# Mixture stages with gathered tiles: one-hot rows in chunks of eight, the shared units ahead of the slot table, result turns behind input turns

### What is the reference?

```python
def _L1_ffn_ref(x, Wr1, br1, Wr2, br2, Ws1, bs1, Ws2, bs2, We1, be1, We2, be2):
    xf = x.reshape(-1, Cc)                                    # 2048 tokens, 128 channels
    logits = relu(xf @ Wr1 + br1) @ Wr2 + br2
    gates = softmax(logits, axis=-1)                          # 8 experts
    tg, ti = jax.lax.top_k(gates, 2)
    tg = softmax(tg / 2, axis=-1)
    out = silu(xf @ Ws1 + bs1) @ Ws2 + bs2                    # shared expert, 512 hidden
    for e in range(8):
        h = silu(xf @ We1[e] + be1[e]) @ We2[e] + be2[e]
        w = jnp.sum(tg * (ti == e), axis=-1)
        out = out + w[:, None] * h
    return out.reshape(Bb, Tt, Cc)

x = x + 0.5 * _L1_ffn_ref(_layernorm(x, axis=-1), ...)
```

### What was edited?

The one-hot rows are made for eight columns of pairs by one operation (two for the narrow one), with the compared values put into PSUM and broadcast, and signalled four times instead of 32. All four shared units run their up and down products ahead of the table's matmuls; all their remainders are on GpSimd, and all their SiLUs are written twice by ScalarE. The four result turns of the shared units follow the table, and then the loop begins at the first gathered tile. In the loop the result turn of the unit before moves from behind the first chunk to behind the second, after the input turn.

```diff
-POOL_UNITS = 2
+POOL_UNITS = BLOCKS
+OH_CHUNK = 8
...
+        b_p, a_p = [B[5][:, n * PAIRS1:(n + 1) * PAIRS1] for n in range(2)]
+        token_p = B[5][:, 2 * PAIRS1:2 * PAIRS1 + TILES]
...
 # ScalarE
-                for w in range(POOL_UNITS):
+                for w in range(BLOCKS):
                     for c in range(ICH):
                         hidden(w, c)
-                shared(0)
-                act.wait_ge(s["dlt"], n1(s, "dlt", 1))
-                act.activation(e2t[:, :], e2t[:, :], ACT.Tanh, scale=0.25).then_inc(s["tanh"], 1)
-                shared(1)
-                for c in range(ICH):
-                    hidden(2, c)
-                for w in range(2, UNITS1):
-                    if 2 < w <= BLOCKS:
+                    if w > 0:
                         shared(w - 1)
+                    if w == 1:
+                        act.wait_ge(s["dlt"], n1(s, "dlt", 1))
+                        act.activation(e2t[:, :], e2t[:, :], ACT.Tanh, scale=0.25).then_inc(s["tanh"], 1)
+                shared(BLOCKS - 1)
+                inputs(BLOCKS)
+                for w in range(BLOCKS, UNITS1):
                     for c in range(ICH):
-                        if w + 1 < UNITS1:
-                            hidden(w + 1, c)
-                        if c == (3 if w == 2 else 1) and w + 2 < UNITS1:
-                            inputs(w + 2)
+                        hidden(w, c)
+                        if c == 1 and w + 1 < UNITS1:
+                            inputs(w + 1)
...
 # VectorE
-                dve.tensor_copy(b_f[:, :], b_u[:, :])
-                ch.step(dve.tensor_copy(a_f[:, :], a_u[:, :]))
-                for n in range(PAIRS1):
+                dve.tensor_copy(token_p, TOKEN)
+                dve.tensor_copy(a_p, a_u[:, :])
+                ch.step(dve.tensor_copy(b_p, b_u[:, :]))
+                for n in range(0, PAIRS1, OH_CHUNK):
+                    part = slice(n, n + OH_CHUNK)
                     t = n % TILES
-                    dve.tensor_scalar(oh_b[:, n, :], COLS, b_f[:, n:n + 1], None, ALU.is_equal)
-                    dve.tensor_scalar(oh_a[:, n, :], COLS[:, 0:TABLE], a_f[:, n:n + 1], TOKEN[:, t:t + 1], ALU.is_equal, ALU.mult)\
-                       .then_inc(s["oh"], 1)
+                    def each(v, cols):
+                        return v.unsqueeze(2).to_broadcast([P, OH_CHUNK, cols])
+                    def every(v, cols):
+                        return v.unsqueeze(1).to_broadcast([P, OH_CHUNK, cols])
+                    ch.step(dve.tensor_tensor(oh_a[:, part, :], every(COLS[:, 0:TABLE], TABLE), each(a_p[:, part], TABLE), ALU.is_equal))
+                    dve.tensor_tensor(oh_a[:, part, :], oh_a[:, part, :], each(token_p[:, t:t + OH_CHUNK], TABLE), ALU.mult)
+                    dve.tensor_tensor(oh_b[:, part, :], every(COLS, P), each(b_p[:, part], P), ALU.is_equal).then_inc(s["oh"], 1)
...
-                lows(2, None)
-                take(0)
...
-                for w in range(2, UNITS1):
-                    if w - 1 >= BLOCKS:
+                for w in range(BLOCKS):
+                    take(w)
+                inputs(BLOCKS)
+                lows(BLOCKS, lambda: inputs(BLOCKS + 1))
+                for w in range(BLOCKS, UNITS1):
+                    if w > BLOCKS:
                         expert_out(w - 1)
                     def between():
-                        take(w - 1)
-                        if w != 2 and w + 2 < UNITS1:
+                        if w > BLOCKS:
+                            take(w - 1)
+                        if w + 2 < UNITS1:
                             inputs(w + 2)
...
 # TensorE
-                for c in range(ICH):
-                    down(1, c)
+                for w in range(1, BLOCKS):
+                    for c in range(ICH):
+                        if w + 1 < BLOCKS:
+                            up(w + 1, c)
+                        down(w, c)
                 for n in range(PAIRS1):
-                    pe.wait_ge(s["oh"], n1(s, "oh", n + 1))
+                    if n % OH_CHUNK == 0:
+                        pe.wait_ge(s["oh"], n1(s, "oh", n // OH_CHUNK + 1))
                     ins = pe.matmul(table, oh_b[:, n, :], oh_a[:, n, :], start=(n == 0), stop=(n == PAIRS1 - 1),
                                     skip_group_check=True)
                 ins.then_inc(s["table"], 1)
+                for w in range(BLOCKS):
+                    turn(w)
+                pe.wait_ge(split_l, SPLITS)
+                turn_in(BLOCKS)
                 for c in range(ICH):
-                    up(2, c)
-                turn(0)
-                pe.wait_ge(split_l, SPLITS)
-                for w in range(2, UNITS1):
+                    up(BLOCKS, c)
+                    if c == 1:
+                        turn_in(BLOCKS + 1)
+                for w in range(BLOCKS, UNITS1):
                     for c in range(ICH):
                         if w + 1 < UNITS1:
                             up(w + 1, c)
                         down(w, c)
-                        if c == 0:
+                        if c == 1 and w + 2 < UNITS1:
+                            turn_in(w + 2)
+                        if c == 1 and w > BLOCKS:
                             turn(w - 1)
-                        if c == (3 if w == 2 else 1) and w + 2 < UNITS1:
-                            turn_in(w + 2)
                 turn(UNITS1 - 1)
```

More of the change, by code:

```diff
@@ L424, in program @@
             s["pass1"] = {3: 0, 5: 1}.get(half)
-        PER1 = dict(xn_out=64, ones_row=1, h1_ps=4, h1=4, logits=1, shifted=1, ex=1, m=1, ranked=1, oh=PAIRS1, table=1, idx=1,
+        PER1 = dict(xn_out=64, ones_row=1, h1_ps=4, h1=4, logits=1, shifted=1, ex=1, m=1, ranked=1, oh=PAIRS1 // OH_CHUNK, table=1, idx=1,
                     spare=1, dlt=1, tanh=1, up=ICH * UNITS1, silu=ICH * UNITS1, hi=UNITS1 - POOL_UNITS, rest_s=ICH * POOL_UNITS,
@@ L1309, in lows @@
                         low(w, c)
-                        if c == 1 and after is not None:
+                        if c == 1:
                             after()
-                lows(2, None)
-                take(0)
                 dve.wait_ge(s["tanh"], n1(s, "tanh", 1))
@@ L1330, in mixture1 @@
                         between()
-                    if w == 2:
-                        inputs(w + 2)
                 expert_out(UNITS1 - 1)
```

### What did one profiled run look like?

The page is one execution under the profiler, slowest core; times in us unless marked ns, Lnnn a source line. Parts: engine busy times, 40 slices in busy tenths (PEclk is TensorE's granted clock), DMA queues, the critical chain, the costliest instruction groups (busy, mean ns, idle before and its releaser), DMA issues.

```text
span 1282.7 us, 16646 instructions
## 1 busy us (share of the span) xinstructions
PE 1012.6 (79%) x5478; PEld 684.5 (53%) x5478; DVE 792.8 (62%) x1706; ACT 569.1 (44%) x983; POOL 453.3 (35%) x378
## 2 busy tenths in 40 slices
PE   2999998999999995999887689960578757699920
PEld 2466675555555534566675467750366535577720
DVE  5677655566666535777765857743598756566732
ACT  2366642355555443466555257640211114476610
POOL 1155500000000000355553356417398513565235
PEclk8999996899999755999988789995698758799975
DMA  4022300000000020022120145612011110346422
GB/s 129 1 66 80 126 1 1 1 3 2 1 1 1 2 67 1 22 75 68 33 83 25 54 128 146 109 47 53 9 19 19 16 45 2 98 127 137 91 57 65
DMA packets 97721, 64.51 MB, mean 50 GB/s; under 512 B 39888, under 2 KB 82046, under 8 KB 97662
## 3 DMA queue, kind: packets, MB, share of 16 engines
q1 hardware_dynamic: 91774, 51.70, 13.5%
q0 software_dynamic: 5888, 12.07, 6.1%
HBM read 36.74 MB, written 12.06 MB: 38 GB/s over the span
## 4 chain that ended last, share of the span: by engine, by line
PE 48%; DVE 23%; issue 12%; ACT 9%; POOL 5%; DMA 1%; another core or an unknown queue 1%; DVEq 1%; SPq 0%; POOLq 0%
PE banks L1880 6%; DVE normed L1165 5%; ACT hid_high L850 5%; PE banks L1917 4%; PE banks L1578 4%; PE banks L1580 4%; PE banks L1579 4%; POOL y_rows L742 4%; PE banks L2013 3%; PE banks L1845 3%; PE banks L1869 2%; PE banks L1619 2%; PE banks L1695 2%; PE banks L1905 2%; DVE normed L1071 2%
## 5 line engine op out<-in xcount | busy, mean ns | idle before, releaser
L1378 DVE TENSOR_REDUCE mx<-banks 128x1 f32<-128x384 f32 (+3 forms) x256 | 117.7, 488 | 88.7 <-PE banks L1880 88.2
L729 POOL DMA_INDIRECT x_rows<-xn_d,idx_u x120 | 125.8, 1048 | 114.1 <-PE banks L1792 46.8
L947 ACT ACTIVATE wide<-banks 128x1024 f32<-128x1024 f32 (+3 forms) x128 | 90.1, 705 | 122.4 <-PE banks L1905 122.1
L1264 DVE TENSOR_TENSOR hid_low<-hid_full,hid_high 128x512 fp32r<-128x512 f32 x136 | 94.4, 694 | 80.7 <-ACT hid_high L889 67.0
L1168 DVE TENSOR_TENSOR hid_low<-normed,hid_high 120x512 fp32r<-120x512 f32 x96 | 92.0, 958 | 67.0 <-ACT hid_high L850 67.0
L887 ACT ACTIVATE hid_full<-banks,be1c 128x512 f32<-128x512 f32 x96 | 66.9, 697 | 84.1 <-PE banks L1580 57.2
L850 ACT ACTIVATE hid_high<-normed 120x512 fp32r<-120x512 f32 x96 | 60.7, 632 | 87.4 <-DVE normed L1165 87.2
L1880 PE MATMUL banks<-aarena 32*128 32x384 f32 (+3 forms) x256 | 93.2, 404 | 0.0
L742 POOL DMA_INDIRECT y_rows<-y_d,pos_u x64 | 60.6, 947 | 89.7 <-DMA y_d<-y_turned 70.8
L1569 PE MATMUL banks<-consts,normed 128*128 128x128 f32 x96 | 23.0, 408 | 80.4 <-DVE normed L1071 67.2
L1578 PE MATMUL banks<-ei_high,w_high 128*120 (+1 forms) x192 | 80.8, 421 | 5.1 <-DVE ei_low L1145 2.8
(11 more groups left out here) (278 smaller groups left out, 2570.6 us busy)
## 6 DMA issues: line engine op xcount, KB each, us to landing
warena<-in_L_ffn_w_kernel SPq DMA_DIRECT2D x32, 344.0 KB, 3.2
y_d<-y_turned SPq DMA_DIRECT2D x30, 256.0 KB
warena<-in_L_ffn_wo_kernel SPq DMA_DIRECT2D x16, 300.0 KB
spare_uh<-u_high SPq DMA_DIRECT2D x14, 256.0 KB
spare_ul<-u_low SPq DMA_DIRECT2D x14, 256.0 KB
spare_dh<-d_high SPq DMA_DIRECT2D x14, 256.0 KB
spare_dl<-d_low SPq DMA_DIRECT2D x14, 256.0 KB
u<-in_L_ffn_We SPq DMA_DIRECT2D x1, 2048.0 KB
```

Source lines behind the costliest of these rows:

```text
L729: pool.indirect_dma_start(x_t[:, v % 3, k, :], None, xn_d[:, :], bass.IndirectOffsetOnAxis(ap=idx_u[:, 4 * TILE_ORDER[v] + k:4 * TILE_ORDE ...
L1378: ins = dve.tensor_reduce(mx[:, j % 2, qt, r:r + 1], B[g % 2][:, at:at + P * (qt + 1)], AX, ALU.max)
```

### How fast was the old version?

| | |
|---|---|
| median of 3 runs | 1282.57 us (1275.92 to 1286.97) |
| the profiled execution | 1284.54 us, span 1282.7 us, mean granted TensorE clock 0.861 |
| busy in the span | PE 1012.6, DVE 792.8, ACT 569.1, POOL 453.3 us |
| first sparse stage, its loop 760 to 857 us | PE 88.17 of 97 us, clock 1.00 |
| second sparse stage, its loop 1131 to 1230 us | PE 88.79 of 99 us, clock 1.00 |
| second sparse stage, from the router to the first gathered tiles, 1061 to 1131 us | PE 53.29, DVE 44.43, ACT 34.38, POOL 32.80 of 70 us, clock 0.80 |

### Did it help?

Faster: a run takes 2.1% less time than it did.

The kernel after the change takes 1252.99 us in the median (1242.10 to 1258.85), the kernel before 1276.31 us timed beside it (1273.82 to 1288.14). The ratio of the runs is 0.979, with a 95% interval of 0.975 to 0.983 (the two medians alone give 0.982): some 2% faster (1.7 to 2.5%), about 27 us by the ratio and 23 us between the medians, where 43 us were forecast. The profiled execution of the kernel after took 1249.35 us.

The account below looks back on a forecast made before the run. The prediction took TensorE to set the loop's pace and the wait for gathered rows to bound the head. Per stage 10.5 + 8 + 2.8 = 21 us, 43 us in all, gave 1240 us, range 1226 to 1258.

Parts of the forecast that it names:

- Loop, forecast 10.5 us a stage: Gathered-tile loop: TensorE's 0.62 to 0.64 us wait for the bias addition goes; 0.75 us a tile over 14 tiles.
- One-hot rows in some 10 us: Head of each stage: VectorE's one-hot rows, done in chunks, take some 10 us, 3.5 us less.
- The shared units' remainders on GpSimd set the time of the indices: Head: 16 remainders end near 1091, shared matmuls near 1093, indices no earlier than near 1095.5; gathers start about as before.
- First tile's matmuls 8 us sooner: Head: first gathered tile's matmuls start at 1106 or 1107 instead of 1114.82, as unit 3 no longer stands between.
- Twelve matmuls fewer in the loop, 2.8 us: Loop: the last shared unit's twelve down-product matmuls are no longer in it, giving 2.8 us a stage.
- The sum of 21 us a stage: Both mixture stages: 10.5 + 8 + 2.8 us each, 43 us in all.
- The loads of spare weights may hold the first tiles: Head: three spare-weight loads start close together with the gathers and may hold the first tiles some microseconds.
- A slow case of about 1297 us: Head: table 8 us later, crowded loads hold first tiles as long, loop's gain lost to gathers; chance of slower 0.02.

Follow-up runs that it names:

- the kernel with bursts: Kernel after, with the gathers of the second to sixth tile each waiting for the landing of the tile before; 1270.25 us, ratio 0.991.

### Why was the prediction right in its direction and 16 us off in size?

The main cause of the measured gain is the order of two turns in the loop. With the result turn behind the input turn TensorE no longer waits for the addition of the bias: the step falls from 7.27 to 6.43 us, 0.84 us over 14 tiles in two stages, 23.5 us. With that move alone, the kernel before took 1259.7 us, and 1282.2 without it, timed beside it: ratio 0.979, which is the ratio of the whole change. The rebuilt head won time too, but a wait that had been inside it grew and took nearly all of that back.

The forecast added three gains for each sparse stage: 10.5 us in the loop, 8 us from an earlier first gathered tile, and 2.8 us from twelve matmuls moved out of the loop.

- *Loop, forecast 10.5 us a stage.* Right in mechanism and a little low: 11.8. The idle time ahead of the result turn was 0.62 to 0.64 us before, and the late restart of the matmuls, which the forecast put at 0.1, was 0.2.
- *One-hot rows in some 10 us.* Right: 10.3 us from the first chunk to the indices, where 13.8 had stood.
- *The shared units' remainders on GpSimd set the time of the indices.* Wrong, though the indices came about when forecast: 18.1 us behind `pre` (the addition that follows the routing counts, from which all stage times are counted), 0.8 to 0.9 us sooner than before. The remainders took 1.27 us each, about as before, and ran back to back from 1048.2 to 1068.4 us, counted from `pre` some 2 us sooner than the forecast had them end; the shared matmuls were over by 1069.4, and the indices came at 1074.0. What set them was still VectorE: the last eight of the table's matmuls waited 1.98 us for their rows. Of VectorE's 3.5 us less for the rows, most went to the small conversions just ahead, which now run beside the remainders: `b_u` took 1.21 us and `a_u` 1.33 us, where 0.18 and 0.17 us had been enough. Timeline before:

```profile
1080.86 0.18 DVE L1214 TENSOR_SCALAR b_u<-pos_u 128x32 uint32<-128x32 uint32 x1
```

The Trainium skill says in "SBUF — State Buffer", section "SBUF: two separate sides", that VectorE and GpSimd share a pair of ports as an exclusive lock, held for the whole instruction, where VectorE's operation is in a two-port mode or has two inputs in SBUF. The trace agrees: 1.21 to 1.33 us is about one remainder. With the old rows, one column at a time, put back in the new order, the first three row operations were hit as well (1.21 to 1.37 us instead of 0.28 to 0.31), the indices came 7.5 us later, and the kernel took 1269.0 us (ratio 0.990).

- *First tile's matmuls 8 us sooner.* Right: 8.4 to 8.6 us.
- *Twelve matmuls fewer in the loop, 2.8 us.* Fits: from the first tile's matmuls to its result it is 16.8 us before and 22.6 after, which is the 2.8 less and the 8.7 us more of TensorE standing still that the next point is about.
- *The sum of 21 us a stage* is where it failed. It took the second tile to follow the first without a wait. In the kernel after, TensorE stood still for 8.1 to 8.7 us ahead of it in both stages: 8.5 + 2.8 + 11.8 − 8.4 = 14.7, and 14.3 and 14.7 were measured. The warning was in the rows of the kernel before: 6.48 us of idle time ahead of the first tile, inside the 19 us that the forecast put down to a shared unit in between. It was the same stand, a wait for a turn that has already run, in the kernel before (12 gathers unbroken, the last at 1110.16). The rebuilding did not remove it; it moved it to the second tile, where it was longer. Timeline before, the input turn and its copy:

```profile
1107.74 0.60 PE L1792 MATMUL banks<-consts,x_rows 128*128 128x128 f32 x4
...
1113.35 0.60 ACT L903 ACTIVATE x_high<-banks 128x512 fp32r<-128x512 f32 x1 [1.57 <-remote]
```

- *The loads of spare weights may hold the first tiles.* The wrong suspect. With two of the three loads delayed, the second tile began 7 to 8 us sooner and the third stood still instead; the kernel took 1249.3 us, no measurable difference from the kernel after (ratios to before of 0.976 and 0.979, with intervals that overlap).
- *A slow case of about 1297 us, with the table 8 us later and the first tiles held as long.* No sum was given that leads to 1297. The table was not late, but the first tiles were held for 8 us, so half of that case came true, for another reason than the loads.

What the stand belongs to: GpSimd's gathers. It came wherever GpSimd issued twelve or more of them without a pause, one every 1.25 us: ahead of the second tile after the change (16 gathers), at the third with the weights delayed (20), at the fourth with the third tile's gathers held back (16, in a second stream), and in the middle of the loop with bursts at first and a stream later. It does not come at once: in the kernel after, with eight gathers issued, the first tile's turned rows were copied 0.04 us behind their turn in both stages, and with twelve or thirteen issued the second tile's were copied 8 to 8.5 us behind theirs. In the kernel after, with the weights delayed, and with the third tile's gathers held back, GpSimd itself then stood idle for 3.1 to 3.9 us behind the last gather before the turn reached it; in the loop of the kernel with bursts the held copy came after 7 us, with the stream still running. With the gathers replaced by SyncE's loads the stand was gone, and the kernel took 1230.7 us, by the ratios (0.962 and 0.979) some 21 us less than after: the 16 us that were missing from the forecast, and a little more, of which 3 us came from earlier indices in the profiled run.

What stays open is how the gathers do it. In the traces TensorE's matmul has run and the engine that waits for it starts late, with idle time put down to "remote" or "issue" or to no one. ScalarE and GpSimd, which both wait for the held turn, start 0.24 us apart in the second sparse stage of the kernel before, of the kernel after and with the third tile's gathers held back, so I read it as TensorE's signals arriving late; but a held-back completion of the matmul itself would look the same. The Trainium skill bears on this in "Perfetto Trace Analysis", section "Per-instruction lifecycle: what the profiler-reported window actually captures": the end of a TensorE instruction is an estimate, and the spreading of its semaphore lies outside the reported time. No run here separates the two. In the loop, pauses of 1.2 us after every four gathers went with prompt copies; whether shorter ones would be enough was not tried.

### What carries over to other kernels?

When a head is rebuilt, price the wait ahead of the second unit of work as well as the first, and ask of each wait in the profile before who ended it: here the idle time behind a turn that had long run did not go away when other work was moved out of it. Where GpSimd issues many gathers in a row beside a chain of short steps between TensorE and ScalarE, look from each turn to its copy; a gap of microseconds there can be a cost of the stream, and here delaying the stream only moved it. Inside a loop in which TensorE sets the pace, a turn that waits for another engine's last addition belongs behind work that doesn't, and here this small move alone gave the ratio of the whole change.

### What did the runs show of the hardware that I had not expected?

- A stream of 12 to 20 indirect gathers, each 0.94 us and 0.30 us apart, went with delays between TensorE's matmuls and their consumers on ScalarE, which began between its ninth and its twelfth gather and reached 4 to 11 us; in the loop, where the gathers pause for 1.2 us or more after every four, a turn's copy started within 0.1 us.
- Some small VectorE operations beside GpSimd's remainders of 1.27 us took about the time of a whole remainder: 1.21 us instead of 0.18 for 32 columns, 1.37 instead of 0.28 for 128. The rows in chunks of eight, which read the compared values from PSUM, kept to 0.66 us for 480 columns, as after the remainders' end (0.65).
